# Dense expert layer: gate rows through memory, a split second product, and TensorE three units ahead

## The diff under test

- A gate row no longer comes from a matmul. The transposed gates are copied to SBUF, written to memory (8 x 512), and each row is read back onto all 128 partitions by a transfer of its own; VectorE then multiplies two operands in SBUF.
- The second product becomes three rounded ones: ScalarE copies the high part of `prod`, GpSimd subtracts for the low part, and the weights of the second stage are split as well.
- TensorE issues first stages three units ahead; an expert takes one of four banks, a shared block a pair of them. `prod` and its parts have four buffers.
- The logits come straight out token-major, in twelve small products in place of three wide ones, a copy and four transposes. The tokens are normalised and transposed two supertiles ahead.

```diff
+AHEAD, RING = 3, 4
-        w_h, w_l = sb("w_h", [P, W1], F32R), sb("w_l", [P, W1], F32R)
+        w_h, w_l = sb("w_h", [P, WF], F32R), sb("w_l", [P, WF], F32R)
+        gate_rows = sb("gate_rows", [P, 2, E, W])
+        gate_scratch = nc.dram_tensor("d_gate_parts", [2, E, W], F32).ap()
-        prod = sb("prod", [P, 2, W])
+        prod = sb("prod", [P, RING, W])
+        prod_h, prod_l = sb("prod_h", [P, RING, W], F32R), sb("prod_l", [P, RING, W], F32R)
+        def banks(u):
+            return (ps_f[2 * u], ps_f[2 * u + 1]) if u < SC else (ps_f[(u - SC) % RING],)
 # SyncE
+                def broadcast_rows(n, par):
+                    sp.wait_ge(m["gT_ready"], n + 1)
+                    sp.dma_start(gate_scratch[par], gT[:]).then_inc(m["gT_stored"], 16)
+                    sp.wait_ge(m["gT_stored"], 16 * n + 16)
+                    for e in range(E):
+                        sp.dma_start(gate_rows[:, par, e, :], gate_scratch[par, e].partition_broadcast(P)
+                                     ).then_inc(row_loaded[par][e], 16)
 # GpSimd
+                pool.wait_ge(m["w2_hi"], 1)
+                pool.tensor_tensor(w_l[:, W1:], w_f[:, W1:], w_h[:, W1:].bitcast(F32), ALU.subtract).then_inc(m["w2_lo"], 1)
+                def body(s, par, first, last):
+                    for u in range(UNITS):
+                        pool.wait_ge(m["prod_hi"], unit(s, u) + 1)
+                        pool.tensor_tensor(prod_l[:, b, :], prod[:, b, :], prod_h[:, b, :].bitcast(F32), ALU.subtract
+                                           ).then_inc(m["prod_lo"], 1)
 # ScalarE
+                def high(s, par, u):
+                    b = (par * UNITS + u) % RING
+                    act.wait_ge(m["prod_ready"], unit(s, u) + 1)
...
+                    act.activation(prod_h[:, b, :], prod[:, b, :], ACT.Copy).then_inc(m["prod_hi"], 1)
                 def body(s, par, first, last):
                     for u in range(UNITS):
                         hidden(s, u)
-                        if not first and u == 4:
-                            output_t(s - 1, 1 - par)
...
                         if not last:
                             if u == 1:
-                                x_high(s + 1, 1 - par)
-                            if u == 3:
-                                logits_t(s + 1)
-                            if u == 5:
-                                exps(s + 1)
-                            if u == 9:
-                                gate_high(s + 1, 1 - par)
+                                exps(s + 1)
+                            if u == 6:
+                                gate_copy(s + 1)
+                        if u == 9 and exists(s + 2):
+                            x_high(s + 2, par)
+                        if not first:
+                            if u == 3:
+                                output_t(s - 1, 1 - par)
+                            if u == 8:
+                                store(s - 1)
+                        if u > 0:
+                            high(s, par, u - 1)
+                        elif not first:
+                            high(s - 1, 1 - par, UNITS - 1)
 # VectorE
-                        dve.tensor_tensor(prod[:, b, :], hid[:, b, :], ps_a[b][:], ALU.mult).then_inc(m["prod_ready"], 1)
+                        dve.wait_ge(row_loaded[par][u - SC], 16 * (s // 2) + 16)
+                        dve.tensor_tensor(prod[:, b, :], hid[:, u % 2, :], gate_rows[:, par, u - SC, :], ALU.mult
+                                          ).then_inc(m["prod_ready"], 1)
                         if not last:
...
-                            if 5 <= u < 5 + ROUTE_PARTS:
-                                route(s + 1, u - 5)
+                            if 1 <= u < 1 + ROUTE_PARTS:
+                                route(s + 1, u - 1)
+                            if u == ROUTE_PARTS:
+                                gates(s + 1)
+                        if not first and u == 6:
+                            residual(s - 1)
+                        if exists(s + 2):
+                            if u == 7:
+                                normalise(s + 2)
+                            if u == 9:
+                                x_low(s + 2, par)
 # TensorE
+                def logits(n, par):
                     pe.wait_ge(m["xT_lo"], n + 1)
+                    for t in range(TPS):
+                        w = slice(t * P, (t + 1) * P)
+                        ins = product3(pe, ps_z[:, t * E:(t + 1) * E], xT_h[:, par, w], xT_l[:, par, w], rw_h[:], rw_l[:],
+                                       True, True)
                 def first_stage(s, par, u):
+                    freed = (-3, -1, 0, 0, 1, 1, 2, 3, 4, 5)[u]
+                    if since(s, 1) or freed >= 0:
+                        pe.wait_ge(m["prod_ready"], unit(s, freed) + 1)
...
-                        ins = pe.matmul(ps_a[b][:], spread[:, u - SC, :], gT[:, par, :], start=True, stop=True)
                 def second_stage(s, par, u):
-                    pe.wait_ge(m["prod_ready"], s * UNITS + u + 1)
-                    pe.matmul(ps_out[par][:], w_f[:, at:at + D], prod[:, b, :], start=u == 0, stop=u == UNITS - 1
+                    pe.wait_ge(m["prod_hi"], unit(s, u) + 1)
+                    pe.matmul(out, w_h[:, at:at + D], prod_h[:, b, :], start=u == 0, stop=False)
+                    pe.matmul(out, w_l[:, at:at + D], prod_h[:, b, :], start=False, stop=False)
+                    pe.wait_ge(m["prod_lo"], unit(s, u) + 1)
+                    pe.matmul(out, w_h[:, at:at + D], prod_l[:, b, :], start=False, stop=u == UNITS - 1
                               ).then_inc(m["prod_free"], 1)
                 def body(s, par, first, last):
                     for u in range(UNITS):
+                        v = u + AHEAD
+                        if v < UNITS:
+                            first_stage(s, par, v)
                         elif not last:
+                            first_stage(s + 1, 1 - par, v - UNITS)
+                        if u == 3 and not last:
+                            gate_transposes(s + 1)
+                        if exists(s + 2):
+                            if u == 7:
+                                pe.wait_ge(m["gT_ready"], s + 2)
+                                x_transposes(s + 2)
+                            if u == 9:
+                                logits(s + 2, par)
+                        if not first and u == 2:
                             output_transposes(s - 1)
                         second_stage(s, par, u)
```

More of the change, by code:

```diff
@@ L1728, in phase_d @@
         bank = [ctx.enter_context(nc.psum_tensor(f"d_bank{i}", [P, 512], F32)) for i in range(8)]
-        ps_h, ps_a, ps_out, ps_z, ps_t = bank[0:2], bank[2:4], bank[4:6], bank[6], bank[7]
+        ps_f, ps_out, ps_z, ps_t = bank[0:RING], bank[4:6], bank[6], bank[7]
         W1 = 2 * HS + E * D
@@ L1738, in phase_d @@
         std = sb("std", [P, NT])
-        spread_f = sb("spread_f", [LOW + E, E, P])
-        spread = sb("spread", [LOW + E, E, P], F32R)
+        gate_rows = sb("gate_rows", [P, 2, E, W])
+        gate_scratch = nc.dram_tensor("d_gate_parts", [2, E, W], F32).ap()
         xn = sb("xn", [P, TPS, D])
         xT_h, xT_l = sb("xT_h", [P, 2, W], F32R), sb("xT_l", [P, 2, W], F32R)
-        lgT = sb("lgT", [E, W])
         ex, s_, sel = sb("ex", [P, TPS, E]), sb("s", [P, TPS, E]), sb("sel", [P, TPS, E])
@@ L1748, in phase_d @@
         gate = sb("gate", [P, TPS, E])
-        gT = sb("gT", [LOW + E, 2, W], F32R)
+        gT = sb("gT", [E, W])
         hid = sb("hid", [P, 2, W])
-        prod = sb("prod", [P, 2, W])
+        prod = sb("prod", [P, RING, W])
+        prod_h, prod_l = sb("prod_h", [P, RING, W], F32R), sb("prod_l", [P, RING, W], F32R)
         oT = sb("oT", [P, W])
-        names = ("agg", "rooted", "newton", "router_loaded", "router_hi", "router_lo", "spread_ready", "loaded", "zeroed", "consts", "w_hi", "w_lo", "stat", "xn_ready", "xt_done", "xT_hi",
-                 "xT_lo", "lgt_done", "lgT_ready", "lg_done", "exp_ready", "rt", "gate_ready", "gt_done", "gT_hi",
-                 "gT_lo", "first_done", "hid_ready", "mid", "prod_ready", "prod_free", "oT_ready", "ot_done", "x_done", "out_stored")
+        names = ("agg", "rooted", "newton", "router_loaded", "router_hi", "router_lo", "loaded", "w_hi", "w_lo", "w2_hi", "w2_lo", "stat", "xn_ready", "xt_done", "xT_hi",
+                 "xT_lo", "lg_done", "exp_ready", "rt", "gate_ready", "gt_done", "gT_ready",
+                 "gT_stored", "first_done", "hid_ready", "mid", "prod_ready", "prod_hi", "prod_lo", "prod_free", "oT_ready", "ot_done", "x_done", "out_stored")
         m = {n: ctx.enter_context(nc.semaphore("d_" + n)) for n in names}
+        row_loaded = [[ctx.enter_context(nc.semaphore(f"d_row_loaded{i}_{e}")) for e in range(E)] for i in range(2)]
         ROUTE_PARTS = 4
@@ L1763, in slots, with exists, unit @@
             body(0, 0, True, False)
-            with eng.Fori(0, NS // 2 - 1) as j:
```

(161 more changed lines are left out.)

5 lines of the change are left out of this document (removed).

## The computation

```python
def _L1_ffn_ref(x, router_w, router_bias, sw1, sw3, sw2, ew1, ew2):
    xf = x.reshape(-1, C)                                    # 8192 x 128
    shared_out = jax.nn.silu(xf @ sw1) * (xf @ sw3) @ sw2    # hidden 256
    s = jax.nn.sigmoid((xf @ router_w.T).astype(jnp.float32))
    sel_scores = s + router_bias.astype(jnp.float32)
    _, topk_idx = jax.lax.top_k(sel_scores, TOP_K)           # 2 of 8
    s_sel = jnp.take_along_axis(s, topk_idx, axis=1)
    denom = s_sel.sum(axis=1, keepdims=True)
    gates = jnp.where(denom > 1e-09, s_sel / (denom + 1e-09), 1.0 / TOP_K).astype(x.dtype)
    comb = jnp.einsum('nke,nk->ne', one_hot, gates)
    h = jax.nn.gelu(jnp.einsum('nd,edh->neh', xf, ew1), approximate=False)   # hidden 128
    y = jnp.einsum('neh,ehd->ned', h, ew2)
    routed_out = jnp.einsum('ned,ne->nd', y, comb)
    return (shared_out + routed_out).reshape(B, T, C)
# x = x + _L1_ffn_ref(_layernorm(x, axis=-1), ...)
```

## Where the time went without the edit

| what | value |
|---|---|
| time, median of 3 | 1879.03 us (1877.56 to 1880.28) |
| profiled execution | 1888.4 us, span 1886.7 us |
| the dense expert stage | from 1463 us of the span to its end |
| one supertile in it (output transposes, L2041, at 1701.37 and at 1726.29 us) | 24.92 us |
| PE / DVE / ACT / POOL busy, whole span | 1514.0 / 1229.9 / 785.9 / 442.3 us |
| granted clock of TensorE, whole span | 0.896 |

### One profiled run, no edit

How to read it: one execution, slowest core, us unless ns; L and a number is a source line. 1 busy time by engine, 2 the same in 40 slices (tenths; PEclk the granted TensorE clock), 3 DMA queues, 4 the chain that set the end, 5 groups by cost and what they waited for, 6 DMA issues and landing times. The chain is left out here.

```text
span 1886.7 us, 54510 instructions
## 1 busy us (share of the span) xinstructions
PE 1514.0 (80%) x20702; PEld 1191.7 (63%) x20703; DVE 1229.9 (65%) x3814; ACT 785.9 (42%) x1451; POOL 442.3 (23%) x457
## 2 busy tenths in 40 slices
PE   5899996679999447777787777777785699999998
PEld 4777775579999436666676666566674355555554
DVE  3777776546666446767686777777765655566654
ACT  3555554233333124444354444444442344444443
POOL 1345545700000253333333333224200000000000
PEclk9999997799999768878788878888887799999999
DMA  2222221452222366555454645455520100000000
GB/s 85 66 78 69 77 77 37 118 66 70 70 70 70 84 110 109 99 90 102 86 102 91 103 86 103 82 100 102 85 45 2 32 6 11 11 11 11 11 11 17
DMA packets 126846, 125.10 MB, mean 66 GB/s; under 512 B 14324, under 2 KB 97268, under 8 KB 126536
## 3 DMA queue, kind: packets, MB, share of 16 engines
q1 hardware_dynamic: 108968, 99.06, 25.6%
q0 software_dynamic: 9248, 19.25, 4.6%
q10 hardware_dynamic: 8448, 4.20, 0.8%
HBM read 79.25 MB, written 43.19 MB: 65 GB/s over the span
## 5 line engine op out<-in xcount | busy, mean ns | idle before, releaser
L2034 PE MATMUL d_bank<-d_prod,d_w_f 128*128 128x512 f32 x320 | 175.0, 629 | 10.6 <-DVE d_prod L1943 9.5
L1535 PEld LDWEIGHTS c_bank<-c_q_ops,c_k_ops 96*128 96x128 bf16 x4096 | 129.5, 99 | 62.6 <-issue 52.2
L1535 PE MATMUL c_bank<-c_q_ops,c_k_ops 96*128 96x16 bf16 x4096 | 130.9, 180 | 38.5 <-issue 38.4
L1426 DVE TENSOR_TENSOR c_att<-c_bank,c_pos 32x64 f32<-32x64 f32 x512 | 127.9, 250 | 47.4 <-PE c_bank L1616 23.6
L1814 ACT ACTIVATE d_hid<-d_bank 128x512 f32<-128x512 f32 x160 | 95.0, 594 | 146.3 <-PE d_bank L2027 127.4
L1269 ACT ACTIVATE c_sc<-c_bank 128x512 f32<-128x512 f32 x128 | 76.4, 597 | 186.0 <-PE c_bank L1544 185.8
L1946 DVE TENSOR_TENSOR d_prod<-d_hid,d_bank 128x512 f32<-128x512 f32 x128 | 87.5, 684 | 96.2 <-ACT d_hid L1814 96.2
L971 PE MATMUL e_bank<-w_w,e_hT 128*128 x1152 | 140.5, 275 | 0.2 <-DVE e_hT L928 0.2
L928 DVE TENSOR_SCALAR e_hT<-e_bank,w_b 128x256 f32<-128x256 f32 x288 | 119.3, 477 | 32.6 <-PE e_bank L48 32.6
L46 PE MATMUL d_bank<-d_xT_h,d_w_h 128*128 128x512 f32 x192 | 140.5, 732 | 0.0
L971 PEld LDWEIGHTS e_bank<-w_w,e_hT 128*128 128x128 f32 x1152 | 135.1, 192 | 0.4 <-issue 0.4
(11 more groups left out here) (353 smaller groups left out, 3706.2 us busy)
## 6 DMA issues: line engine op xcount, KB each, us to landing
c_k_ops<-c_k_parts SPq DMA_DIRECT2D x96, 256.0 KB
c_q_ops<-c_q_parts SPq DMA_DIRECT2D x96, 128.0 KB, 3.7
e_xs<-x_slots SPq DMA_DIRECT2D x72, 128.0 KB, 2.1
y_slots<-e_y SPq DMA_DIRECT2D x72, 128.0 KB, 1.8
c_k_parts<-c_k_p SPq DMA_DIRECT2D x16, 512.0 KB
a_ctx_f<-in_ctxT SPq DMA_DIRECT2D x16, 256.0 KB, 2.9
x<-in_x SPq DMA_DIRECT2D x16, 256.0 KB, 3.1
w_w<-in_w SPq DMA_DIRECT2D x16, 256.0 KB
```

Of the source, the lines that this page charges most:

```text
L1426: ins = dve.tensor_tensor(att[k * SQ:(k + 1) * SQ, bs, t], out[:, k // 2, :, t], pos[u * SQ:(u + 1) * SQ, :, k, bs].rearrange("p t b -> p ...
L1535: pe.matmul(out[:, b // 2, h, :, b % 2], k_ops[:, par, h, bb * 2 * S:(bb + 1) * 2 * S], q_ops[:, par, h, bb // 2, t0:t0 + QT, bb % 2], sta ...
L2034: pe.matmul(ps_out[par][:], w_f[:, at:at + D], prod[:, b, :], start=u == 0, stop=u == UNITS - 1).then_inc(m["prod_free"], 1)
```

## Timing with the edit

New time over old: 1.0191, so slower.

The changed kernel takes 1911.05 us (median; 1908.58 to 1923.34), the kernel before 1878.3 us in the same runs: a ratio of 1.0191, 95% interval 1.0143 to 1.024. It is slower, by 1.4 to 2.4%; 1815 us was forecast.

The account below looks back on a forecast made before the run. TensorE was taken to bound the dense expert stage: 19.2 us of work plus 1.2 of stalls made 20.4 us per supertile, 4.5 less. Over sixteen, 1879 - 72 + 8 = 1815 us, range 1796 to 1842.

Parts of the forecast that it names:

- TensorE set the pace before: Dense expert stage: TensorE, busy 48.85 of 50 us at full granted clock, sets the pace; time taken off shortens the kernel.
- its work would fall from 24.92 to 19.2 us a supertile: TensorE, dense expert stage: rounded products save 5.8 us over eight experts, shared units perhaps 0.3 each; logits add 0.7.
- 1.2 us a supertile for stalls: Dense expert stage: allowance for third products awaiting copy and subtraction and for early gate transposes, giving 20.4 us per supertile.
- GpSimd's 12.7 us of subtractions: GpSimd, per supertile: ten new subtractions of about 1.27 us each, for the low parts of the second products.
- The wait for copy and subtraction ahead of the third product: Each unit's third product waits for copy and subtraction in turn; counted within the 1.2 us of stalls per supertile.
- the gate transposes stand where VectorE's routing may not be ready: TensorE's queue: gate transposes may come before VectorE's routing is ready; counted within the 1.2 us of stalls per supertile.
- 8 us back at the start and the end of the stage: Stage ends: splitting second weights, first gate-row trip through memory, and one last copy and subtraction add 8 us.
- The strongest way to the other side: Gate-row transfers, if repeated reads ran at 66 GB/s: 32 us per supertile, near 1990 us; slower outcome given 0.05.
- the 0.7 us allowed over the old pair: Token-major logits on TensorE: twelve small products, each loading 128x128 weights, estimated to cost 0.7 us more than before.

## Afterwards

### Why the prediction was wrong

The main cause of the measured outcome is that GpSimd's subtractions, which make the low part of the second product, hold VectorE up. With GpSimd subtracting only 8 of the 512 columns of each unit the kernel took 1816.0 us (called the narrow kernel below); with that, and a full-width subtraction into a tile that nobody reads, it took 1908.0 us, where the full change takes 1911.1. So 92 us hang on GpSimd's full-width subtractions although nothing waits for their result, and the narrow kernel gained 62 us on the 1878.3 us of before.

Point by point:

- The prediction said that TensorE set the pace before, and that its work would fall from 24.92 to 19.2 us a supertile: right. In the narrow kernel a supertile takes 21.04 us, of which TensorE waits 2.1 (23.6 us for gates, 5.8 for banks and 4.7 for high parts over sixteen supertiles), which leaves 18.9 us. Rounded products do follow one another at 0.23 us.
- It allowed 1.2 us a supertile for stalls, which made 20.4 us, and 1815 us in all: this step failed. It weighed GpSimd's 12.7 us of subtractions against GpSimd's own time only, and took VectorE's work as what it had been. In the full change a supertile takes 27.31 us, 8.1 more than the 19.2. VectorE's busy time is about 21.3 us a supertile (39.0 of 50 us over three stretches) against 14.2 in the narrow kernel: 7.1 us are spent standing behind GpSimd. Five routing instructions of 0.18 to 0.42 us take 1.2 to 1.5 us, the product with the gate rows 0.85 in place of 0.69 us, and the normalising 0.58 in place of 0.34 us each. From the first comparison of the routing to the finished gates, on which TensorE waits, it is 8.9 us in place of 4.7.
- The lost busy time is not the whole account. With the subtraction into the spare tile VectorE was busy 19.1 us a supertile, only 4.9 more than in the narrow kernel, and a supertile was as long as in the full change, 27.31 us. What the two have in common is the 8.9 us up to the finished gates.
- Which instructions are hit could be read from their operands. Those hit have two inputs in SBUF, or are tensor_scalar instructions on SBUF; one with an operand in PSUM took its usual 0.69 us during a subtraction. Replacing the gate matmul moved the gate operand from PSUM to SBUF, and so made eight more instructions a supertile of the kind that is hit; no run kept that operand in PSUM beside the split product, so their share, about 1.3 us a supertile by the means above, is read from the rows alone. The Trainium skill, SBUF — State Buffer, "Who interferes with whom", states this: a VectorE instruction with two SBUF inputs contends with a GpSimd instruction that reads SBUF, one with at most one SBUF input outside the two-port modes does not, and the second to issue blocks for the whole instruction. With that rule the trace agrees, down to a multiplication of 3.15 us beside a subtraction of 3.18 us. The prediction listed no such price.
- The trace of the kernel before held a case of it already, in the stage ahead, beside the very subtraction (1299.60 us, 1.27 us long) from which the prediction took its 1.27 us. A VectorE instruction that otherwise takes 0.17 us took 1.25 us there:

```profile
1299.65 1.25 DVE L1404 TENSOR_SCALAR c_neg_max<-c_tmax 128x8 bf16<-128x8 f32 x1
...
1303.81 0.17 DVE L1404 TENSOR_SCALAR c_neg_max<-c_tmax 128x8 bf16<-128x8 f32 x1
```

- The wait for copy and subtraction ahead of the third product was named as a cost: it is there, 16 us in the stage, but small. Taken away with GpSimd kept busy, it gave back 3 us, within the spread of the runs.
- The prediction said that the gate transposes stand where VectorE's routing may not be ready: right as a place, 4.65 us a supertile in the full change, and 1.49 us in the narrow kernel. It is where the delay shows and not its cause: with the transposes moved three units later that wait was zero, the granted clock 1.00 in place of 0.86, and a supertile still 27.30 us, with the idle time moved to the second products. That run leaves open how much of its pace is its own new wait on ScalarE.
- The prediction gave 8 us back at the start and the end of the stage. That did not show: sixteen times the 2.39 us by which a supertile grew are 38.2 us, and the stage grew by 30.9, so start and end, with the first and the last supertiles, took about 7 us less.
- The strongest way to the other side was said to be the traffic of the gate rows, at 1990 us. That was the wrong rival: while they land the DMA queues move 271 GB/s and TensorE's products start 0.23 us apart, and with the transfers kept and the second product in f32 the kernel took 1809.1 us.
- Twelve token-major logit products cost less than the 0.7 us allowed over the old pair (wide products and transposes): the trace's critical chain shows 0.11 us for each, 1.3 us, against 0.7 us for the three wide ones and 0.34 for the transposes, so about 0.3 us more.

The kernel with the second product in f32 also shows that the split was worth nothing even unhindered: 20.73 us a supertile against 21.04 in the narrow kernel. Three rounded products save TensorE time, but bring ten copies on ScalarE (36.97 of 50 us busy against 24.78), and the saved time went into waits.

### What to carry to other kernels

Before work is moved to an idle GpSimd, look at what VectorE runs beside it: each instruction there with two SBUF inputs, and each tensor_scalar on SBUF, may have to be charged a whole GpSimd instruction, here about 1 us on one of 0.2 us. An operand left in PSUM kept VectorE clear of this, so taking it from PSUM to SBUF has a price that its own duration (0.684 against 0.689 us) does not show. When a stall is named by the trace, move it once: if the period stays (27.31 and 27.30 us), the stall alone did not set it, and the next question is what the move itself made wait.

### What the runs showed of the hardware

- A GpSimd subtraction is itself only a little slower for the contention: 1.37 us in the mean, against 1.27 us for the same shape in the stage ahead. That is about 1 us a supertile, beside the 7.1 us that VectorE lost.
- TensorE's granted clock fell during the stop of 4.6 us in each supertile (0.74 in the mean of the stop) and was 0.50 (1.2 GHz) behind it; it rose again after about 4 us of unbroken products. With stops of 1.5 us it stayed at 1.00. In the run with no long stop the clock was 1.00 and the time the same, so a lower clock in the rows is no proof of a loss.
- The eight gate rows of 2 KB were each read back onto 128 partitions at once. Over 7.5 us in which they landed the queues moved 271 GB/s, and 1.86 of the 2.04 MB moved were gate rows: repeated reads of the same row were not slow.
